# Attention on one core: the order in which q's and k's rows are stacked, and the wait in front of each row of maxima

**Profile.** The page is one execution under the profiler, slowest core; times in us unless marked ns, Lnnn a source line. Parts: engine busy times, 40 slices in busy tenths (PEclk is TensorE's granted clock), DMA queues, the critical chain, the costliest instruction groups (busy, mean ns, idle before and its releaser), DMA issues. The chain is left out here.

```text
span 4730.8 us, 75183 instructions
## 1 busy us (share of the span) xinstructions
PE 4006.5 (85%) x18884; PEld 1774.1 (38%) x18884; DVE 3290.3 (70%) x6558; ACT 2422.1 (51%) x4532; POOL 3448.3 (73%) x1737
## 2 busy tenths in 40 slices
PE   1999999999999999999489979687887878877887
PEld 0233223333333233333088644343444444444443
DVE  5777677677777767677122652588888888888887
ACT  0466566666666666666322553244444444444444
POOL 1499889898989989899633220477777777777776
PEclk9899999999999999999799989899999999999999
DMA  4111111111111111111287778699999999999998
GB/s 176 46 50 45 44 53 43 43 52 53 47 49 44 49 41 49 53 52 32 99 349 276 298 265 219 236 373 362 385 375 369 372 375 377 376 373 362 381 379 321
DMA packets 301217, 939.83 MB, mean 199 GB/s; under 512 B 40736, under 2 KB 74144, under 8 KB 290512
## 3 DMA queue, kind: packets, MB, share of 16 engines
q0 software_dynamic: 165888, 604.05, 33.1%
q1 hardware_dynamic: 133840, 330.43, 20.9%
q10 hardware_dynamic: 1152, 1.57, 0.1%
HBM read 780.62 MB, written 104.43 MB: 187 GB/s over the span
## 5 line engine op out<-in xcount | busy, mean ns | idle before, releaser
L1387 POOL DMA_INDIRECT gat<-gather_table,idc x1152 | 1342.4, 1165 | 552.9 <-issue 466.6
L578 DVE TENSOR_REDUCE nmx<-mring 128x1 f32<-128x512 f32 x2048 | 1285.6, 676 | 555.6 <-PE mring L684 542.2
L526 ACT ACTIVATE pr<-ering 128x512 f32<-128x512 f32 x2048 | 1140.7, 601 | 794.7 <-PE ering L704 789.2
L406 POOL TENSOR_TENSOR psum<-psum,pr 128x2048 f32<-128x2048 f32 x256 | 1157.5, 4521 | 58.1 <-POOL psum L406 32.0
L1503 PE MATMUL pac<-smt,wds 128*128 128x512 f32 x2304 | 1095.5, 620 | 26.1 <-ACT smt L1402 26.1
L684 PE MATMUL mring<-ks,qs 96*128 96x512 f16 x2048 | 805.8, 395 | 83.2 <-DMA ks<-qkl 79.9
L704 PE MATMUL ering<-qs,ks 98*128 98x512 f16 x2048 | 803.6, 394 | 69.9 <-ACT pr L526 37.9
L1402 ACT COPY smt<-ptr 128x512 f32<-128x512 f32 x576 | 335.5, 583 | 805.1 <-PE ptr L1515 803.9
L1455 DVE SCALAR_TENSOR_TENSOR pbb<-gat,wtc,pa 128x256 f32<-128x256 f32 x1152 | 513.1, 479 | 268.5 <-ACT pa L1412 264.8
L1515 PE MATMUL ptr<-cst,sm 128*128 128x128 f32 x2304 | 374.4, 288 | 328.1 <-DVE sm L1469 327.6
L406 POOL TENSOR_TENSOR psum<-pr 128x2048 f32<-128x2048 f32 x128 | 580.0, 4531 | 85.9 <-ACT pr L526 84.7
(11 more groups left out here) (126 smaller groups left out, 2814.0 us busy)
## 6 DMA issues: line engine op xcount, KB each, us to landing
toep<-toe SPq DMA_DIRECT2D x32, 2048.0 KB, 7.9
gather_table<-pix SPq DMA_DIRECT2D x64, 512.0 KB, 8.2
va<-v_pixel_major SPq DMA_DIRECT2D x40, 512.0 KB, 14.0
gat<-gather_table,idc POOLq DMA_INDIRECT x1152, 6.5
xs<-xa SPq DMA_DIRECT2D x16, 1024.0 KB, 4.8
xin<-xa SPq DMA_DIRECT2D x16, 1024.0 KB, 5.4
v_pixel_major<-vt SPq DMA_DIRECT2D x32, 512.0 KB, 3.1
attn_out<-yo SPq DMA_DIRECT2D x64, 256.0 KB, 2.4
```

The costliest lines, as they stand in the source:

```text
L406: gp.tensor_tensor(total, part[0] if x == 1 else total, part[x], ALU.add).then_inc(s_add, 1)
L526: act.activation(pr[:, step % NT, n % HQ, :], ering[n % 2][:, :], ACT.Exp).then_inc(s_e, 1)
L578: dve.tensor_reduce(nmx[:, g, n // CH, n % CH:n % CH + 1], mring[n % 3][:, :], AX.X, ALU.max, negate=True).then_inc(s_mf, 1)
L1387: gp.indirect_dma_start(gat[:, r, :, :].rearrange("p q c -> p (q c)"), None, tab, bass.IndirectOffsetOnAxis(ap=idc[:, e, u:u + 1], axis=0) ...
```

**Starting point.**

| | before |
|---|---|
| median time of three runs, us | 4744.9 |
| the profiled execution's own time, us | 4732.69 |
| its span, us | 4730.8 |
| attention, 114 to 2250 us: TensorE busy, us | 2003.97 of 2136 |
| attention: GpSimd busy, us | 1866.49 |
| attention: VectorE busy, us | 1535.46 |
| attention: ScalarE busy, us | 1327.05 |
| attention: granted TensorE clock, share of full | 0.97 |
| all first waits of the maximum pass for the copy of k's low row, us | 79.9 in 31 waits, the longest 10.96 |

**Computes.**

```python
qkv = _bn(_conv(_gn(x), qkv_w), ...)           # 1x1 convolution
qkv = qkv.reshape(Ba, Na, NUM_HEADS, 3 * HEAD_DIM).transpose(0, 2, 3, 1)   # Ba 16, Na 1024
q, k, v = ...                                   # 32 channels each
attn = softmax(einsum('bhdn,bhdm->bhnm', q, k) * HEAD_DIM ** -0.5)
out = einsum('bhdm,bhdn->...', v, attn)         # then a 7x7 depthwise convolution of v is added, and a projection
```

**Patch.** The copies are put in another order: all three rows of q first (high, high, low), then all three rows of k (high, high, low). Before, the queue waited for all four tiles of q and k and then alternated q and k, both low rows last. Now each row of high parts has a wait of its own, for q's two tiles or for all four. The low row of q, with its wait for GpSimd's first remainder, now stands ahead of all of k's rows. In `max_rows` each of the two rows waits for its own part, where one wait for both parts stood before.

```diff
-                for dst, r, src, t in ((qs2, 0, qkh, 0), (ks2, 0, qkh, 1), (qs2, 2, qkh, 0), (ks2, 1, qkh, 1),
-                                       (qs2, 1, qkl, 0), (ks2, 2, qkl, 1)):
+                for dst, r, src, t in ((qs2, 0, qkh, 0), (qs2, 2, qkh, 0), (qs2, 1, qkl, 0),
+                                       (ks2, 0, qkh, 1), (ks2, 1, qkh, 1), (ks2, 2, qkl, 1)):
                     if src is qkl:
                         eng.wait_ge(s_hl, j * 4 + (2 * g + t + 1))
+                    else:
+                        eng.wait_ge(s_qke, qcount(j, g, (t + 1) * CH))
                     for h in heads:
                         eng.dma_start(dst[HD * r:HD * r + HD, odd, g, h, :], src[HD * h:HD * h + HD, t, :]
                                       ).then_inc(s_stk[g], 16)
...
                     def stack(j, odd, g, heads=range(HQ)):
 
-                        sp.wait_ge(s_qke, qcount(j, g, QKN))
                         stack_rows(sp, j, odd, g, heads)
 
                     def max_rows(j, odd, g):
-                        sp.wait_ge(s_ms, j * (2 * HG) + (2 * g + 2))
                         for r, src in ((96, mhi), (97, mlo)):
+                            sp.wait_ge(s_ms, j * (2 * HG) + (2 * g + (r - 95)))
                             sp.dma_start(qs2[r:r + 1, odd, g, :, :].rearrange("o h n -> o (h n)"),
                                          src[:, g, :]).then_inc(s_mrow[g], 16)
```

**Predicted.** TensorE was taken to bound the attention stage (2004 of 2136 us busy); a net gain of 1.8 to 3.2 us an area, 27 to 48 us over fifteen areas, gave 4709 us, range 4682 to 4735.

**Effect.** New time over old: 0.9933, so faster.

| | before | changed |
|---|---|---|
| median time, 11 runs each, us | 4744.9 (4722.29 to 4767.61) | 4715.84 (4701.0 to 4725.72) |
| ratio to before | 1 | 0.9933, 95% interval 0.9911 to 0.9956 |
| the profiled execution's own time, us | 4732.69 | 4721.08 |
| its span, us | 4730.8 | 4719.3 |
| attention's last denominator matmul starts at, us | 2327.86 | 2298.83 |

The account below looks back on a forecast made before the run.

Parts of the forecast that it names:

- Group 0: Stop at the maximum pass: k's low row starts 3.4 us earlier, slow matmuls go, 4.7 us gained an area.
- Group 1: Stop at the maximum pass grows to about 2.5 us: 0.9 and 0.6 us lost, perhaps 1.4 us for slow matmuls.
- The queue: Group 1: k's high copies stand behind the wait for q's remainder, 1097.6 against 1096.71, 0.9 us lost.
- GpSimd's lag: Group 1: GpSimd, busy 1866 of 2136 us, won't follow the faster TensorE entirely; another 0.6 us lost.
- Slow matmuls: Group 1: the stop, grown to about 2.5 us, may bring slow matmuls behind it, 1.4 us.
- The sum: Both groups together: net gain 1.8 to 3.2 us an area, 27 to 48 us over fifteen areas.
- The other side: GpSimd's remainders end both stops: group 0 gains nothing, group 1 loses 0.9 and 1.4 us; 35 us, 4780 us; no chance given.
- The row of maxima: Maximum pass: the earlier high maximum row saves some 0.3 us off the path, so nothing.

**Why the prediction was about right, and where its terms were off.**

**The main cause.** The kernel became 29 us faster because TensorE's stop in group 0 of every area shrank from 3.5 to 0.58 us, 4.38 us an area with the slow matmuls behind it, while its stop in group 1 grew from between 1.0 and 1.5 us to between 2.0 and 2.5 us and took 2.20 us an area back. (The 16 areas are worked through in two head groups each. The stop stands at the first matmul of the maximum pass, which waits until the last copy, k's low row, has landed; GpSimd makes the low rows as float16 remainders of q and of k.)

The change did two things to the in-order queue that issues the copies, and they worked against each other. Sending q's high copies as soon as q's tiles were there, ten microseconds ahead of k's last tile, took them out of the queue behind k's tiles. With the early start alone (the old order kept) attention ended 58.4 us earlier (2327.86 to 2269.47 us) and the kernel took 0.9883 of the time before. Putting q's low row, and with it the wait for GpSimd's remainder, ahead of k's eight high copies gave half of that back. With the new order alone attention ended 31.3 us later (2359.16 us) and the kernel took 1.0069. Together they gave 29.0 us and 0.9933. The parts add up within 2 us: 58.4 - 31.3 = 27.1. (The separate waits of the two rows of maxima were in all three.)

**Group 0: predicted 4.7 us an area gained, measured 4.38.** The step was that k's low row would leave as soon as GpSimd has its remainder, 3.4 us earlier, that the stop of 3.5 us would shrink to 0.2 us, and that the slow matmuls behind it, 1.4 us, would go. The row did leave at 1017.54 us against a remainder that ended at 1017.51, and the stretch that holds the stop (from the second to the third denominator matmul of the group) fell from 18.58 to 14.20 us. The size was a little too large because the stop was priced one to one. Where the copies no longer set it, the maximum pass began 0.97 us after the score matmul before it instead of the usual 0.22, 0.58 us of it idle: its first matmul also waits for VectorE to finish the previous group's maxima, which the prediction left out. Stops a little longer than that cost little: 14.20 us of stretch at 0.58 us of stop, 14.33 at 0.95 (the early start alone), 14.40 at 1.02 and 14.61 at 1.23 (group 1, before or with the early start). By these numbers some 0.8 us of every stop here are free; what absorbs the part above 0.58 us is not traced. By this estimate the stop of 3.5 us had cost 2.7 us, where the prediction took 3.3, and the remaining 1.7 us fall to the slow matmuls, where it took 1.4.

**Group 1: predicted 1.5 us lost, or 2.9 with slow matmuls; measured 2.20.** Three terms stood in it.

- The queue: k's low row was to leave 0.9 us later. It left 1.0 us after its remainder, where before it left at once, and the stop grew from between 1.01 and 1.52 us to between 2.03 and 2.52 us. Right. With all high copies sent ahead of both low rows the stop fell back to 1.02 to 1.17 us, the stretch to 14.45 us, and the kernel to 0.9861 of the time before.
- GpSimd's lag, 0.6 us: wrong, it is zero. Measured from TensorE's first denominator matmul of group 1 (1076.93 us before, 1059.92 us after the change), q's remainder starts 11.03 us later and k's 17.62 us later, before and after the change alike. Before, GpSimd's idle times behind group 0's stop (1.36, 1.13, 1.44 and 0.20 us, 4.13 in all) were that stop handed on; with the stop gone GpSimd worked through, and kept step, if only just: 0.1 us of idle time is left ahead of its sum at 1057.06 us. GpSimd was busy 1866 of 2136 us, and its slack lay where the removed stop had put it.
- Slow matmuls: "may bring" was the right word. In the changed kernel eight of thirteen areas had them behind a stop of 2.0 to 2.5 us and five did not; the stretch took 15.4 to 15.5 us without and 16.8 to 18.7 with them, 1.4 us more on the mean of all thirteen (16.88). Behind a stop of 3.5 us every stretch of group 0 took 18.3 us or more, 4.1 us above one without a stop; behind stops of 1.0 to 1.2 us no stretch took more than 14.6 us. Before the change the stops of 1.34 to 1.52 us in group 1 brought them once in four areas (16.2 us behind a stop of 1.36).

The rows of GpSimd's lag, in TensorE's timeline before and after the change and in GpSimd's after it:

```profile
1076.93 1.04 PE L729 MATMUL den<-psum,ones 128*32 128x512 f32 x8
...
1059.92 1.04 PE L730 MATMUL den<-psum,ones 128*32 128x512 f32 x8
...
1055.69 1.27 POOL L427 TENSOR_TENSOR yo<-num,dnm 128x512 f32<-128x512 f32 x1
1057.06 4.53 POOL L407 TENSOR_TENSOR psum<-pr 128x2048 f32<-128x2048 f32 x1
```

**The sum.** Predicted 1.8 to 3.2 us an area; the two stretches gave 4.38 - 2.20 = 2.18. A further 0.45 us an area was lost elsewhere, nearly all of it around the loop's back edge, which comes once in two areas (the stretch there took 19.00 us before and 19.44 after, on the mean). At that edge TensorE stands between 2.4 and 4.0 us in all six kernels, and the four variants run beside the change took 19.20 to 19.63 us, whether faster or slower in all; what moves it stays open. Over fifteen areas 135.86 - 134.13 = 1.73 us make 26 us; attention's first score came 2.3 us earlier, which also varied between the variants (160.29 to 162.36 us). The point predicted, 36 us, was the middle of the range; the measured 29 us lay in its lower half, for the slow matmuls came in most areas and the back edge took its 0.45 us. That it lay so near is in part luck: the lag of 0.6 us that did not come offset most of the 0.3 us by which group 0 fell short and of the 0.45 us at the back edge, which the sum did not have.

**The other side.** The rival was that GpSimd's remainders end both stops, so that the change gains nothing in group 0. There they did not: before the change k's low row left 3.4 us after its remainder, held by the copies in front of it. In group 1 they set when the queue may go on: with both remainders taken one sum earlier, and nothing else changed, the stop shrank to VectorE's 0.58 us, the stretch fell to 14.19 us and the kernel to 0.9865.

**The row of maxima** that goes without waiting for the low one was predicted to bring nothing. The trace agrees: only the first score of the first area waits for such a row (3.31 us before, 2.99 after), and no later group does. The separate wait was not run alone.

**What to carry to other kernels.**

In a queue that issues in order, a wait holds everything behind it: sort transfers by when their data is ready, and put the one with the latest producer last, whatever tensor it belongs to. Price a wait on the critical engine by the second-latest releaser, not by its own length; the wait that you remove uncovers the next one. And before calling a nearly busy engine the next limit, look at whether its idle time lies right behind the stop that you are about to remove.

**What the runs showed of the hardware.**

Copies of 64 KB left SyncE's queue every 0.62 us (eight in 4.96 us) and landed 2.0 us after issue (median): the time to issue them, not to move them, set when the last one was there. In the first area the changed kernel had four such copies leave SyncE's queue from 102.65 us on and four ScalarE's from 102.66 us on, and they took 2.41 and 2.69 us: with twice the data on its way, a copy still left each queue every 0.60 to 0.67 us. The Trainium skill, "DMA: Bandwidth & Descriptors", section "Issuing engines are not separate DMA queues", says that the time to start a DMA is usually small relative to the DMA itself; here each copy took 0.62 us to start against 2.0 us to land, and 24 copies took 15 us to start, so this case is an exception.

TensorE's start-to-start of the 512-column matmuls was 0.22 us ahead of the stops and 0.43 us in the slow stretch at 1487 us, its two clock levels (2.4 and 1.2 GHz): the granted clock was 1.00 of full from 1480 to 1484 us and 0.50 from 1486.5 to 1490 us, behind the stop of 2.52 us. Stops of 2.0 to 2.5 us brought the slow level in some areas and not in others, at the same place of the same program. The Trainium skill, "TensorE: Matmul & The Clock Gate", section "Wait — 56ns, not 53.3ns?", gives 215.7 and 426.7 ns for the two levels; the trace agrees.
